# Attention: when the strided scores of the next tile are issued, and what stands between them and its first window scores

### Which function is being tuned?

```
# 16 heads of 16, WINDOW 128, STRIDE 64
causal = cols <= rows
local = jnp.abs(rows - cols) <= WINDOW
strided = cols % STRIDE == 0
mask = causal & (local | strided)
attn = jnp.einsum('bhqd,bhkd->bhqk', q, k) * HEAD_DIM ** (-0.5)
attn = softmax(jnp.where(mask, attn, -inf))
out = jnp.einsum('bhqk,bhkd->bhqd', attn, v)      # back to (B, T, C), then @ w_out
```

### What does the change do?

On TensorE, in step gr = 3, the order was: strided scores of t + 1, window scores of (t + 1, 0), `flatten_O(t - 1)`. It becomes: window scores of (t + 1, 0), `flatten_O(t - 1)`, strided scores of t + 1. On VectorE `maxima` is split into `window_tops` and `shifts`; in step gr = 3 the order becomes: window maximum of (t + 1, 0), `normalise(t - 1)`, strided maximum, shift of (t + 1, 0). ScalarE's order stays. No instruction is added or removed.

```diff
--- before.py
+++ after.py
@@ -2145,11 +2145,15 @@
                 dve.wait_ge(s["top_s_ready"], t + 1)
                 nc.vector.tensor_scalar(shift_s[:], top_s[:], -0.25, None, ALU.mult).then_inc(s["shift_s_ready"], 1)
 
-            def maxima(t, gr):
+            def window_tops(t, gr):
 
                 h = slice(gr * GH, (gr + 1) * GH)
                 dve.wait_ge(s["S_ready"], t * NGR + gr + 1)
                 nc.vector.tensor_reduce(top_w[:, h], S_ps[gr % 2][:], AX.X, ALU.max).then_inc(s["tops"], 1)
+
+            def shifts(t, gr):
+
+                h = slice(gr * GH, (gr + 1) * GH)
                 dve.wait_ge(s["tops"], t * NGR + gr + 1)
                 dve.wait_ge(s["shift_s_ready"], t + 1)
                 wait(dve, "exp_done", GH * ((t - 1) * NGR + gr + 1))
@@ -2198,15 +2202,22 @@
                 strided_keys(b)
 
             strided_tops(0)
-            maxima(0, 0)
+            window_tops(0, 0)
+            shifts(0, 0)
 
             def tile(t, p, b):
                 for gr in range(NGR):
                     if gr < NGR - 1:
-                        maxima(t, gr + 1)
-                    elif not is_last(t):
-                        strided_tops(t + 1)
-                        maxima(t + 1, 0)
+                        window_tops(t, gr + 1)
+                        shifts(t, gr + 1)
+                    else:
+                        if not is_last(t):
+                            window_tops(t + 1, 0)
+                        if not is_first(t):
+                            normalise(t - 1)
+                        if not is_last(t):
+                            strided_tops(t + 1)
+                            shifts(t + 1, 0)
                     if gr == 2:
                         shift_strided(t)
                         if is_first(t):
@@ -2214,8 +2225,6 @@
                             dve.wait_ge(s["zeroed"], 2 + BATCH)
                             for seq in range(BATCH):
                                 strided_values(seq)
-                    if gr == 3 and not is_first(t):
-                        normalise(t - 1)
                     if gr:
                         take_PT0(t, gr - 1)
                     elif not is_first(t):
@@ -2409,17 +2418,19 @@
                 for gr in range(NGR):
                     if gr < NGR - 1:
                         scores(t, p, b, half, gr + 1)
-                    elif not last:
-                        scores_strided(t + 1, 1 - p, next_b)
-                        scores(t + 1, 1 - p, next_b, half + p, 0)
+                    else:
+                        if not last:
+                            scores(t + 1, 1 - p, next_b, half + p, 0)
+                        if not is_first(t):
+                            flatten_O(t - 1, t * NGR + 2)
+                        if not last:
+                            scores_strided(t + 1, 1 - p, next_b)
                     before = [(t, b, gr - n) if gr >= n else (t - 1, prev_b, gr - n + NGR) for n in (1, 2)]
                     turned, used = [None if is_first(t) and gr < n else v for n, v in zip((1, 2), before)]
                     if gr == 1 and not is_first(t):
                         turn_strided(t - 1)
                     if gr == 0 and not is_first(t, 2):
                         turn_O(t - 2, t * NGR - 1)
-                    if gr == 3 and not is_first(t):
-                        flatten_O(t - 1, t * NGR + 2)
                     if turned:
                         turn_P(turned[0], turned[2], 0)
                     if used:
```

### What did one profiled run look like?

How to read it: one execution, slowest core, us unless ns; L and a number is a source line. 1 busy time by engine, 2 the same in 40 slices (tenths; PEclk the granted TensorE clock), 3 DMA queues, 4 the chain that set the end, 5 groups by cost and what they waited for, 6 DMA issues and landing times. The chain is left out here.

```text
span 3324.0 us, 54445 instructions
## 1 busy us (share of the span) xinstructions
PE 2661.3 (80%) x20624; PEld 2182.6 (66%) x20624; DVE 1957.9 (59%) x3154; ACT 1728.6 (52%) x3182; POOL 1382.8 (42%) x744
## 2 busy tenths in 40 slices
PE   0499867888899888798499996648888887499993
PEld 0398644566666556697479996536666666389992
DVE  8754416888888889554633333646666665533333
ACT  0443427898888988442154442225555553154540
POOL 8110007988888987111076771000000001267750
PEclk9699888999999999898599998879999996599996
DMA  6111634332233330213333323765555555323216
GB/s 245 51 44 33 190 112 78 85 78 63 56 78 90 78 68 25 70 45 114 134 105 103 99 69 98 250 195 112 107 108 108 111 111 182 100 84 104 95 52 210
DMA packets 280768, 344.02 MB, mean 103 GB/s; under 512 B 29939, under 2 KB 222325, under 8 KB 277844
## 3 DMA queue, kind: packets, MB, share of 16 engines
q1 hardware_dynamic: 264020, 304.97, 33.9%
q0 software_dynamic: 12288, 31.60, 2.9%
q10 hardware_dynamic: 4224, 4.19, 0.4%
HBM read 234.37 MB, written 108.02 MB: 103 GB/s over the span
## 5 line engine op out<-in xcount | busy, mean ns | idle before, releaser
L912 POOL TENSOR_TENSOR mam_dBu<-mam_Bq,mam_dtu 128x1024 f32<-128x1024 f32 x256 | 603.1, 2386 | 37.4 <-DVE mam_h L1073 21.4
L1073 DVE TENSOR_TENSOR_SCAN mam_h<-mam_dA_ps,mam_h_last,mam_dBu 128x512 f32<-128x512 f32 x384 | 466.1, 1267 | 63.8 <-ACT mam_dA_ps L972 40.8
L1170 PE MATMUL mam_hT_ps<-g_ident,mam_h 128*128 128x128 f32 x2048 | 331.9, 298 | 73.0 <-ACT mam_hT L985 70.3
L1170 PEld LDWEIGHTS mam_hT_ps<-g_ident,mam_h 128*128 128x128 f32 x2048 | 273.3, 196 | 162.9 <-ACT mam_hT L985 117.7
L972 ACT ACTIVATE mam_dA_ps<-mam_dt,g_neg_A 128x512 f32<-128x512 f32 x512 | 364.5, 712 | 18.9 <-DVE mam_h L1073 17.6
L1692 ACT ACTIVATE expert_hid_high<-expert_h_ps,expert_b 128x512 fp32r<-128x512 f32 x256 | 176.4, 689 | 352.7 <-PE expert_h_ps L98 326.4
L985 ACT COPY mam_hT<-mam_hT_ps 128x512 f32<-128x512 f32 x512 | 307.4, 601 | 63.7 <-PE mam_hT_ps L1170 63.5
L102 DVE TENSOR_TENSOR expert_hid_low<-expert_h_ps,expert_hid_high 128x512 fp32r<-128x512 f32 x256 | 177.1, 692 | 233.1 <-ACT expert_h_ps L1692 233.1
L1318 POOL TENSOR_TENSOR route_rstd<-route_mv,g_minus_half 128x4 f32<-128x4 f32 x16 | 19.4, 1214 | 676.7 <-DVE route_mv L1334 676.7
L2248 ACT ACTIVATE att_probs<-att_S_ps,att_shift 128x256 f32<-128x256 f32 x512 | 201.0, 476 | 189.3 <-DVE att_shift L2156 185.6
L96 PE MATMUL expert_y_ps<-expert_w_high,expert_hid_high 128*128 128x256 f32 x1024 | 285.6, 279 | 0.0
(11 more groups left out here) (310 smaller groups left out, 6823.4 us busy)
## 6 DMA issues: line engine op xcount, KB each, us to landing
mam_Bq<-bc_T SPq DMA_DIRECT2D x32, 1024.0 KB, 13.3
att_Kw<-k_parts SPq DMA_DIRECT2D x128, 256.0 KB, 4.8
proj_T<-inp_o SPq DMA_DIRECT2D x16, 1024.0 KB, 5.9
done<-g_zeros SPq DMA_DIRECT2D x32, 512.0 KB, 8.2
expert_w<-in_fc_T_dram SPq DMA_DIRECT2D x16, 1024.0 KB, 5.0
expert_w<-in_fc_dram SPq DMA_DIRECT2D x16, 1024.0 KB, 5.9
att_qz<-q_parts SPq DMA_DIRECT2D x128, 128.0 KB, 5.1
mam_hs<-proj_T SPq DMA_DIRECT2D x8, 1030.0 KB, 6.1
```

The source lines that it names most:

```text
L912: nc.gpsimd.tensor_tensor(dBu[b // 2 % NB][:], Bq[q][:, m:m + 2, :], dtu[:, k:k + 1, :].to_broadcast([P, 2, BLK]), ALU.mult)\
L1073: nc.vector.tensor_tensor_scan(h[U % NH][:, m, :], dA_ps[b % NA][:], dBu[b // 2 % NB][:, m % 2, :], first, ALU.mult, ALU.add).then_inc(s[" ...
L1170: t = nc.tensor.transpose(hT_ps[e % NP][:, j * P:(j + 1) * P], flat[:, tile * QS + j::NTB], g["ident"][:])
```

### How long did it take before?

| | before |
|---|---|
| median of 3 runs | 3322.34 us (3321.98 to 3333.99) |
| profiled execution | 3325.79 us, span 3324.0 us, mean granted clock 0.909 |
| TensorE busy | 2661.3 us (80%) |
| VectorE busy | 1957.9 us (59%) |
| ScalarE busy | 1728.6 us (52%) |
| window maxima (L2152), 128 of them | 156.8 us busy, 75.2 us idle before, 74.6 of it for the scores |
| exponentials (L2248), 512 of them | 201.0 us busy, 189.3 us idle before, 185.6 of it for the shift |

### What was expected?

TensorE was taken to set the pace in attention. Per tile 2.1 us of waits go, 2.5 us come, and with burst ends it grows by 0.5 us; some 30 tiles give 15 us: 3337 us, range 3322 to 3350.

### What happened to the run time?

New time over old: 1.0074, so slower.

| | before | after |
|---|---|---|
| median of 5 runs | 3325.96 us (3321.98 to 3333.99) | 3350.85 us (3345.67 to 3352.05) |
| ratio, 95% interval | | 1.0074 (1.0063 to 1.0085) |
| span of the profiled execution | 3324.0 us | 3350.3 us |
| attention, first to last shift of the strided scores | 526.4 us | 550.4 us |
| one ordinary tile | 16.9 and 17.1 us in turn | 17.51 us |

The change makes the kernel slower by 25 us, and 24 us of that lie in attention. TensorE has the same instructions there.

A forecast was written before the change was run, and what follows sets the result against it.

The forecast's parts named there:

- What sets the pace, and the waits that go: TensorE paces attention; its waits of 0.83, 0.91 and some 0.4 us a tile go, 2.1 us in sum.
- The first new wait: On TensorE, the turning of the outputs waits 1.6 us for the bank that ScalarE's copy empties.
- The second new wait: On TensorE, the turning of the normalised output waits 0.9 us for ScalarE's next copy, which moves by 1.05 us.
- The sum of an ordinary tile: In attention, 2.1 us of waits go and 2.5 us come; the tile grows by 0.5 us, some 30 tiles give 15 us.
- the unoverlapped ends of two bursts: Term added to the waits that go and come in a tile, with which it grows by 0.5 us; no own size given.
- The rest of it is TensorE without gaps and passes this on.: The remainder of each tile is gapless TensorE work, so the tile's growth of 0.5 us is passed on in full.
- the half per cent that was called likeliest: Whole kernel: a time within 0.5% of the one before, chance 0.50; slower by over 0.5% had 0.40.
- The other side that was named: ScalarE's copy comes earlier or its delay is hidden; 2.1 against 1.6 us wins 0.5 us a tile: 3307 us.

### Why the prediction missed

**Main cause.** The turning of the finished outputs was put between the next tile's window scores and its strided scores. It needs a PSUM bank that ScalarE empties only after five exponentials, so TensorE waits 1.79 us a tile there (55.8 us in 31 waits), and the strided scores, the shift and the next exponentials wait with it. With only ScalarE's copy moved ahead of those exponentials, a tile took 15.71 us instead of 17.51 and the kernel 3287.71 us instead of 3350.85; with the turning on TensorE and the normalising on VectorE put behind the strided scores, maximum and shift, the kernel took 3296.72 us. The kernel before takes 3325.96 us.

**What sets the pace, and the waits that go: right.** TensorE was said to set the pace in attention. Its waits of 0.83 us ahead of the strided scores, of 0.91 us for the normalised output and of some 0.4 us ahead of the output projection, in each tile, were to vanish. The first two are gone from the trace, and the 13.8 us of the third, over all tiles, have shrunk to 2.7. The waits named here and below grew by 16.6 us in all (65.7 to 82.3), and the tiles behind the first by 16.3 us apart from the clock.

**The first new wait: right in place, a little small.** Foreseen was a turning of the outputs that waits 1.6 us for ScalarE's copy; measured are 1.79 us. The turning came when forecast, counted from the fourth group's scores (5.38 us against 5.35), but TensorE was free for it earlier: the window scores start some 0.5 us into the matmuls ahead of them, not at their end.

**The second new wait: right in place, a little small.** The exponentials of the next tile's first group were to slip by 1.05 us and slipped by 1.28 (8.72 against 7.44 us behind the fourth group's scores). The turning of the normalised output behind them was to wait 0.9 us for ScalarE's next copy, and waits 1.01 us in ordinary tiles.

**The sum of an ordinary tile: right, in part by luck.** Forecast was 0.5 us more a tile and 15 us in all; measured are 17.51 against 16.98 us, 0.53 us a tile, and 16.3 us over the 30 tiles behind the first. But the forecast had 2.5 us of new waits against 2.1 us of old ones, which gives 0.4, and made it 0.5 by "the unoverlapped ends of two bursts", for which it gave no row and which no row of the runs shows by itself. Measured are new waits of 1.79 and 1.01 us, 0.3 us more than forecast; the term made up for part of that.

**The step that failed: "The rest of it is TensorE without gaps and passes this on."** It took the speed of TensorE's work as fixed. But the longest wait of an ordinary tile had grown from 0.91 to 1.79 us, and in some tiles the granted clock fell to its lower level right behind it, 1.00 ahead and a mean of 0.59 in the 3.8 us after. Such a tile takes 1.1 us more, and there are six. With the wait filled by eight extra matmuls the dips behind the first tile vanished and attention was 6.9 us shorter. The clock had no term in the sum: 15 us were forecast, and measured are 16.3 us of longer tiles at full clock, 6.3 us of clock and 1.4 us in the first tile. The clock carried the result from within the half per cent that was called likeliest to 0.74%. Why six tiles have a dip, and the others with the same wait have none, stays open.

**What was chance.** The measured 3350.85 us lie 0.85 us above the top of the range. The forecast counted from 3322.34 us for the kernel before, whose median over five runs is 3325.96: 3.6 us of the distance between 3337 and 3350.85 us are this, and without them the time would have been within the range with the clock still left out.

The Trainium skill, "TensorE: Matmul & The Clock Gate", section "HAM oscillation — how this bites in real kernels", describes a loop in which TensorE waits once an iteration, is throttled, and pays the slow clock again each time. The trace agrees in kind, with a wait on another engine in place of a DMA's, but not in each iteration: behind the first tile six dips in 30 tiles, with a wait of about 1.8 us in each.

**The other side that was named** was that the second new wait, for ScalarE's next copy, would vanish, at 3307 us. It did not: 23.8 us of it are in the trace.

### What carries over to other kernels?

Before an instruction is moved forward in an in-order queue, ask which buffer it needs and when the engine that empties it gets to that in its own order; everything behind the instruction inherits its wait, here a side task holding up the strided scores that the next tile's shift needs. Where a reordering puts a wait on TensorE, look for a second reordering, on the engine that releases it: one copy moved on ScalarE turned a loss of 25 us into a gain of 39 us. And where a reordering makes a wait of TensorE longer, ask what its clock will do: here the forecast of waits alone was right to a few tenths of a microsecond a tile, and still gave 15 us of the 24 that attention lost.

### What did the runs show of the hardware?

Two kernels with the same chain of waits and the same 17.5 us in an ordinary tile differ by 6.9 us in attention, by whether TensorE is idle or busy with useless matmuls in a wait of 1.79 us. In ordinary tiles, waits of up to 0.91 us (before the change) and of 1.14 us (with the copy moved) left the granted clock at 1.00; with waits of 1.79 us it dipped six times in 30 tiles. With VectorE's order put back, waits of 1.78 and 2.17 us stood in one tile and there were 28 dips in all of attention. In the first tile the kernel with the copy moved has a dip as well, where TensorE had waited 3.44 us for a DMA. Whether the longest wait counts or the sum of a tile's waits, which grew too (2.1 us before, 2.8 us after), the runs do not separate. The Trainium skill, "TensorE: Matmul & The Clock Gate", section "Part 1: The HAM clock gate (the "warmup" mystery)", gives two states, 2.4 GHz and half of it. The rows agree: turning four 128x128 blocks took 0.60 us in one state and 1.06 us in the other.
